# A two-unit attention step with one unit ahead of the third score, the last sums of h2 in two column parts, and own places for the last output tile's operands

**Trace summary.** How to read it: one execution, slowest core, us unless ns; L and a number is a source line. 1 busy time by engine, 2 the same in 40 slices (tenths; PEclk the granted TensorE clock), 3 DMA queues, 4 the chain that set the end, 5 groups by cost and what they waited for, 6 DMA issues and landing times.

```text
span 2884.4 us, 41710 instructions; the slowest of 8 cores (2875.0 to 2884.4 us)
## 1 busy us (share of the span) xinstructions
PE 2752.9 (95%) x14272; PEld 1317.6 (46%) x14272; DVE 1568.2 (54%) x2729; ACT 912.0 (32%) x1413; POOL 244.8 (8%) x363
## 2 busy tenths in 40 slices
PE   5999999999998899989999999999999999999995
PEld 3455555555544444434444444444444444444442
DVE  5434344444444467766666666666666752265544
ACT  3433344343333211233333333333333430052111
POOL 0100000000000000001111111111111100001222
PEclk9999999999999999999999999999999999999997
DMA  8531231131104254322222222222221465558996
GB/s 235 121 64 29 36 54 34 32 55 32 34 18 77 97 197 177 137 63 61 61 61 61 61 61 61 61 61 61 61 61 46 141 219 186 187 162 253 277 277 205
DMA packets 108651, 301.23 MB, mean 104 GB/s; under 512 B 44832, under 2 KB 45216, under 8 KB 102304
## 3 DMA queue, kind: packets, MB, share of 16 engines
q0 software_dynamic: 38512, 141.15, 20.3%
q1 hardware_dynamic: 69936, 157.42, 17.4%
HBM read 241.48 MB, written 90.70 MB: 115 GB/s over the span
## 4 chain that ended last, share of the span: by engine, by line
PE 86%; DMA 6%; DVE 3%; issue 2%; ACT 2%; SPq 0%; POOL 0%; DVEq 0%; ACTq 0%; POOLq 0%
PE ps L1603 35%; PE ps L1503 15%; PE ps L1668 14%; PE ps L1512 7%; PE ps L1582 6%; PE ps L1551 2%; PE ps L1562 2%; DMA ZZ<-zs 2%; DMA CF<-x 1%; DMA out<-YF 1%; PE ps L1536 1%; ACT PR L1292 1%; PE ps L1539 1%; PE ps L1537 1%; PE ps L1594 1%
## 5 line engine op out<-in xcount | busy, mean ns | idle before, releaser
L1603 PE MATMUL ps<-AT,WS 128*128 128x512 bf16 x2816 | 640.2, 381 | 6.4 <-DVE FX L951 6.1
L1668 PE MATMUL ps<-SL,ZZ 128*128 128x512 bf16 x2464 | 539.7, 382 | 17.1 <-DVE SL L1026 8.9
L1603 PE MATMUL ps<-HD,WS 128*128 128x512 bf16 x2112 | 484.8, 379 | 1.9 <-DVE XO L866 1.9
L1503 PE MATMUL ps<-AT,WQK 128*128 128x512 bf16 x2048 | 462.6, 379 | 0.0
L1603 PEld LDWEIGHTS ps<-AT,WS 128*128 128x128 bf16 x2816 | 275.8, 98 | 341.6 <-issue 11.4
L1668 PEld LDWEIGHTS ps<-SL,ZZ 128*128 128x128 bf16 x2464 | 241.8, 98 | 314.8 <-issue 29.1
L1603 PEld LDWEIGHTS ps<-HD,WS 128*128 128x128 bf16 x2112 | 206.3, 98 | 252.2 <-issue 3.2
L1503 PEld LDWEIGHTS ps<-AT,WQK 128*128 128x128 bf16 x2048 | 196.7, 98 | 217.0 <-issue 0.2
L817 DVE TENSOR_REDUCE STT<-ps 128x1 f32<-128x640 f32 (+4 forms) x256 | 177.9, 735 | 185.5 <-PE ps L1539 137.3
L837 DVE COPY PT<-ps 128x1024 bf16<-128x1024 bf16 (+2 forms) x176 | 96.4, 578 | 318.0 <-PE ps L1551 317.9
L1512 PE MATMUL ps<-WV,AT 128*128 128x512 bf16 x1024 | 234.2, 383 | 0.4 <-DMA WV<-wl 0.4
(11 more groups left out here) (147 smaller groups left out, 2730.1 us busy)
## 6 DMA issues: line engine op xcount, KB each, us to landing
ZZ<-zs SPq DMA_DIRECT2D x90, 704.0 KB, 5.9
zs<-ZS POOLq DMA_DIRECT2D x44, 640.0 KB, 5.6
WR<-wgu SPq DMA_DIRECT2D x44, 512.0 KB, 3.5
CF<-x SPq DMA_DIRECT2D x16, 1024.0 KB, 11.9
WQK<-wl POOLq DMA_DIRECT2D x32, 512.0 KB, 5.3
XO<-x SPq DMA_DIRECT2D x16, 1024.0 KB, 5.4
x1s<-XO POOLq DMA_DIRECT2D x16, 1024.0 KB, 4.7
zs<-ZB POOLq DMA_DIRECT2D x88, 128.0 KB, 2.6
```

What stands on the lines that cost most here:

```text
L1503: ins = e.matmul(o, w[:, k * P:(k + 1) * P], h1T(k, q * 512, 512), start=(k == 0), stop=(k == NKE - 1))
L1603: ins = e.matmul(bank(u, b), wset(n, w, k), moving(p, m, k), start=(k == 0 and m not in "547"), stop=(k == 7), skip_group_check=True)
L1668: return e.matmul(dbank(n, m), ZZ[ZSLOT[n, m]][:, k * P:(k + 1) * P], SL[k][:, s:s + 512], start=start, stop=stop, skip_group_check=True)
```

**Timings so far.**

- time, median of 3 runs: 2889.88 us (2888.03 to 2892.55)
- profiled execution: its time, its span: 2885.93 us, 2884.4 us
- PE busy / DVE / ACT / POOL: 2752.9 / 1568.2 / 912.0 / 244.8 us
- PE busy in 200 to 830 us, of 630: 617.66 us
- PE busy in 830 to 970 us, of 140: 120.54 us
- PE busy in 1215 to 1262 us, of 47: 35.06 us, granted clock 0.89
- PE busy in 1262 to 2272 us, of 1010: 1010.00 us
- one Q/K/V unit in the attention stage: 16 matmuls, 3.45 us from the start of the first to the next work
- last matmuls end, last store is issued: 2852.4 us, 2871.4 us

**Computes.**

```python
def _sliding_window_attn(q, k, v, window):        # B, H, S, d; window 512
    ...
    scores = jnp.einsum('bhnid,bhnjd->bhnij', qc, kc) * scale
    ...
    band = (j >= i) & (j <= i + C)
    ...
    probs = jax.nn.softmax(scores, axis=-1)
    out = jnp.einsum('bhnij,bhnjd->bhnid', probs, vc)
    return out.reshape(B, H, S, d)

def _qlinear(x, wq, scale):
    W = (wq.astype(jnp.float32) - ZERO_POINT) * scale[:, None]
    return jnp.einsum('bsd,hd->bsh', x, W)

def reference(x, w_qkv, w_out, wq_gate, s_gate, wq_up, s_up, wq_down, s_down):
    ...
    x = x + _layernorm(_L0_attn_ref(_layernorm(x), w_qkv, w_out))
    x = x + _layernorm(_L0_ffn_ref(_layernorm(x), wq_gate, s_gate, wq_up, s_up, wq_down, s_down))
    return x
```

**Modification.** Three parts. (1) In an attention step of two units, one now stands ahead of scores 2 and 3 (before: none ahead, one after them, one behind the transposes); in a step of four or more the middle group is larger; of three it stays. (2) The sums of h2's second half (p = 1) are made in a part of 384 columns, which doesn't need the last tile, and one of 128; the first three of them stand behind unit 0 of the gate/up stage, the rest inside unit 1. Weight set 1 is converted ahead of the last tile's rstd and summed in the output stage, the last tile's transposes stand ahead of unit 1's wait for it, and ScalarE copies them out ahead of unit 0's gates. (3) The last output tile's y has a place of its own (YL), its loads are issued as the products that use these places end, its right half is stored by SyncE's queue, and the final operations of the last two tiles stand behind the last product's sums and statistics.

```diff
--- before.py
+++ after.py
@@ -89,7 +89,7 @@
         n = len(mine)
-        cut = [n // 3, 2 * n // 3 if n > 1 else n]
+        cut = [1, max(1, n - 1)] if n > 1 else [0, n]
         out += [("sc", h, c, 0), ("sc", h, c, 1)]
@@ -294,6 +294,7 @@
         XL23 = placed("XL23", 1024, F32, 16896)
+        YL = placed("YL", 1024, F32, 0)
         YF = [placed(f"YF{i}", 512, F32, at) for i, at in enumerate((30720, 179968, 95232, 210688))]
@@ -376,6 +377,7 @@
         y_ld, xt_ld, x01_ld, xl_ld = sems("y_ld", 4), sems("xt_ld", 2), sem("x01_ld"), sems("xl_ld", 2)
+        yl_ld, ol_w = sem("yl_ld"), sem("ol_w")
         f_va, f_lv, f_rs, f_nm, f_x = sem("f_va"), sem("f_lv"), sem("f_rs"), sem("f_nm"), sem("f_x")
@@ -527,6 +529,9 @@
             sync_down(e)
+            e.wait_ge(o_rdy, 46)
+            e.dma_start(out_d[rows(dn_tiles(15)[1]), 1024:2048], XL23[:]).then_inc(ol_w, 16)
+            e.wait_ge(ol_w, 16)
 
@@ -715,28 +720,30 @@
                     i = 2 * (n - 8) + t
-                    if i == 14:
-                        e.wait_ge(d_mm, dn_mm(n, 4))
-                        pool_x01(e, 15)
                     if i < 14:
...
                         pool_x01(e, i + 1)
-                    e.wait_ge(o_rdy, 3 * i + 1)
-                    e.dma_start(out_d[rows(dn_tiles(n)[t]), 1024:2048], xt(i)[:]).then_inc(xt_w[t], 16)
+                    if i < 15:
+                        e.wait_ge(o_rdy, 3 * i + 1)
+                        e.dma_start(out_d[rows(dn_tiles(n)[t]), 1024:2048], xt(i)[:]).then_inc(xt_w[t], 16)
                     for b in range(2):
                         e.wait_ge(o_rdy, 3 * i + 2 + b)
-                        e.dma_start(out_d[rows(dn_tiles(n)[t]), 512 * b:512 * b + 512], YF[2 * t + b][:]
+                        e.dma_start(out_d[rows(dn_tiles(n)[t]), 512 * b:512 * b + 512], yf(i, b)
                                     ).then_inc(yf_w[2 * t + b], 16)
-                    if n + 1 < NDN:
-                        if i != 13:
-                            e.wait_ge(xt_w[t], 16 * (n - 7))
-                            pool_xt(e, n + 1, t)
+                    if i < 13:
+                        e.wait_ge(xt_w[t], 16 * (n - 7))
+                        pool_xt(e, n + 1, t)
+                        if i == 12:
+                            e.wait_ge(d_mm, dn_mm(15, 5))
+                            pool_xt(e, 15, 1)
                         pool_y(e, n + 1, t)
-                    if i == 13:
-                        e.wait_ge(d_mm, dn_mm(15, 5))
-                        pool_xt(e, 15, 1)
-            for t in range(2):
-                e.wait_ge(xt_w[t], 16 * 8)
+                    elif i == 13:
+                        e.wait_ge(d_mm, dn_mm(15, 4))
+                        pool_x01(e, 15)
+                        e.wait_ge(d_mm, dn_mm(15, 7))
+                        e.dma_start(YL[:], y_d[rows(dn_tiles(15)[1]), 0:1024]).then_inc(yl_ld, 16)
+            e.wait_ge(xt_w[0], 16 * 8)
+            e.wait_ge(xt_w[1], 16 * 7)
             for b in range(4):
@@ -746,6 +753,10 @@
             return XL01 if i == 15 else X01
+
+        def yf(i, b):
+
+            return YL[:, 512 * b:512 * b + 512] if i == 15 else YF[2 * (i % 2) + b][:]
 
@@ -852,6 +863,8 @@
                         dve_wsum(e, 0, i)
+            for i in range(1, 5):
+                dve_wsum(e, 1, i)
 
@@ -860,6 +873,8 @@
             dve_aggr(e, c, 0, y_va)
+            if st == NST - 1:
+                dve_wsum(e, 1, 0)
             e.wait_ge(y_rs, st + 1)
@@ -881,27 +896,30 @@
 
-        def dve_hsum(e, p, n):
+        def dve_hsum(e, p, n, part=0):
+
 
             i = HSUMS[n]
-            b11, b12, b21, b22 = (hblk(p, q) for q in ((0, 0), (0, 1), (1, 0), (1, 1)))
+            lo, w = (0, 512) if p == 0 else ((0, 384), (384, 128))[part]
+            b11, b12, b21, b22 = (hblk(p, q, lo, w) for q in ((0, 0), (0, 1), (1, 0), (1, 1)))
+            done = 5 * p + 5 * part
             if n == 0:
-                e.wait_ge(h2_ev, 8 * p + 8)
+                e.wait_ge(h2_ev, 8 if p == 0 else 15 + part)
                 if p == 1:
...
             if i == 0:
-                e.tensor_tensor(hd(p, 0), b11, b22, ALU.add).then_inc(hx_rdy, 1)
+                e.tensor_tensor(hd(p, 0, lo, w), b11, b22, ALU.add).then_inc(hx_rdy, 1)
             elif i == 1:
-                e.tensor_tensor(hd(p, 1), b11, b12, ALU.add).then_inc(hx_rdy, 1)
+                e.tensor_tensor(hd(p, 1, lo, w), b11, b12, ALU.add).then_inc(hx_rdy, 1)
             elif i == 2:
-                e.wait_ge(hx_rdy, 5 * p + 1)
+                e.wait_ge(hx_rdy, done + 1)
                 e.tensor_tensor(b12, b12, b22, ALU.subtract).then_inc(hx_rdy, 1)
             elif i == 3:
-                e.tensor_tensor(hd(p, 2), b21, b22, ALU.add).then_inc(hx_rdy, 1)
+                e.tensor_tensor(hd(p, 2, lo, w), b21, b22, ALU.add).then_inc(hx_rdy, 1)
             else:
-                e.wait_ge(hx_rdy, 5 * p + 4)
+                e.wait_ge(hx_rdy, done + 4)
                 e.tensor_tensor(b21, b21, b11, ALU.subtract).then_inc(hx_rdy, 1)
@@ -988,19 +1006,19 @@
             new = {0: 2 * j + 1, 1: 2 * j + 2, 2: 2 * j + 2, 3: 2 * j + 3}[r]
+            if u == 0 and k == 5:
+                for i in range(3):
+                    dve_hsum(e, 1, i, 0)
             if u == 1 and k < 5:
-                dve_hsum(e, 1, k)
+                for i in ((3,), (4, 5), (6, 7), (8,), (9,))[k]:
+                    dve_hsum(e, 1, i % 5, i // 5)
             if u == NUNIT - 4 and k in (2, 4):
...
                 dve_dsum(e, 4 + k // 2 if k < 5 else 7)
-            if new == 1:
-                if k in (2, 3, 4):
-                    for i in ((0, 1), (2, 3), (4,))[k - 2]:
-                        dve_wsum(e, 1, i)
-            elif new < NHT:
+            if 1 < new < NHT:
                 if u % 2:
@@ -1042,6 +1060,7 @@
             dve_final_stats(e, NDN - 1, 1)
+            dve_final(e, NDN - 1, 0)
             dve_final(e, NDN - 1, 1)
@@ -1136,7 +1155,6 @@
                 dve_final_stats(e, n, 0)
-                dve_final(e, n, 0)
             e.wait_ge(d_mm, dn_mm(n, 6))
@@ -1214,8 +1232,11 @@
                 if b < 2:
-                    e.wait_ge(y_ld[2 * t + b], 16 * (n - 7))
-                    y = out = YF[2 * t + b][:]
+                    if i < 15:
+                        e.wait_ge(y_ld[2 * t + b], 16 * (n - 7))
+                    else:
+                        e.wait_ge(yl_ld, 16)
+                    y = out = yf(i, b)
                     x = x01(i)[:, 512 * b:512 * b + 512]
@@ -1310,6 +1331,9 @@
                     act_h2(e, st)
+                if st == NST - 2:
+                    e.wait_ge(proj_mm, 4 * NST)
+                    act_wset(e, 1)
 
@@ -1357,10 +1381,8 @@
             e.wait_ge(c_sg, 32)
-            e.wait_ge(proj_mm, 4 * NST)
-            act_wset(e, 1)
+            act_h2(e, NST - 1)
             act_gate(e, 0)
-            act_h2(e, NST - 1)
             for u in range(1, NUNIT):
@@ -1426,20 +1448,27 @@
                     act_final(e, n - 1, 1)
+            act_final_rstd(e, NDN - 1, 0)
+            act_final_rstd(e, NDN - 1, 1)
             act_final(e, NDN - 1, 0)
...
 
+        def act_final_rstd(e, n, t):
+            i = 2 * (n - 8) + t
+            if i >= 2:
+                e.wait_ge(f_x, 4 * (i - 1))
+            act_rstd(e, LN[f"f{t}"], f_va, f_lv, f_rs, i + 1)
+
         def act_final(e, n, t):
             c, i = LN[f"f{t}"], 2 * (n - 8) + t
-            if i >= 2:
-                e.wait_ge(f_x, 4 * (i - 1))
-            act_rstd(e, c, f_va, f_lv, f_rs, i + 1)
+            if n < NDN - 1:
+                act_final_rstd(e, n, t)
             e.wait_ge(f_nm, i + 1)
...
             for b in range(2):
-                y = YF[2 * t + b][:]
+                y = yf(i, b)
                 e.wait_ge(f_x, 4 * i + 3 + b)
@@ -1608,17 +1637,18 @@
                 n, p = u // 2, u % 4 // 2
+                if u == 1:
+                    pe_h2(e, NST - 1)
                 e.wait_ge(ws_rdy, 2 * (u // 4) + u % 2 + 1)
...
                 elif u == 1:
-                    pe_h2(e, NST - 1)
                     e.wait_ge(x1p, 64)
                 elif u == 2:
-                    e.wait_ge(hx_rdy, 7)
+                    e.wait_ge(hx_rdy, 12)
                 elif u == 3:
-                    e.wait_ge(hx_rdy, 10)
+                    e.wait_ge(hx_rdy, 15)
                 done = z_rdy if u % 2 else f_g
@@ -1635,12 +1665,12 @@
                 elif u == 2:
-                    e.wait_ge(hx_rdy, 8)
+                    e.wait_ge(hx_rdy, 13)
                 pe_product(e, u, "1", "s1", 2)
...
                 if u == 2:
-                    e.wait_ge(hx_rdy, 10)
+                    e.wait_ge(hx_rdy, 15)
                 e.wait_ge(f_w, u + 1)
```

**Outcome.** Faster: a run takes 1.3% less time than it did.

The changed kernel takes 2854.61 us (median of 4 runs, 2850.89 to 2856.67), the kernel before in the same runs 2891.22 us. The ratio is 0.9873, with a 95% interval of 0.9856 to 0.9891: 36.6 us less, between 31.5 and 41.6 us.

A forecast was written before the change was run, and what follows sets the result against it. TensorE is busy nearly without a break outside three places, so its idle time there counts: attention heads -15, gate/up start -6, tail -7, together -28 us, giving 2862 us, range 2856 to 2869; faster 0.97, same 0.02, slower 0.01.

The forecast's parts named there:

- Where the waits are: Attention heads: scores 2 and 3 each wait for an exponential; 30 waits in 15 two-unit steps whose chunk isn't 0.
- That nothing new would wait there: Attention steps: after score 3, some 4.8 us of unit and transposes still cover the last exponential's about 2.6 us.
- Their price, 15 us: Attention heads: one unit (3.45 us) ahead of score 2 removes all 30 waits, 15.0 us in total.
- Start of the gate/up stage, 6 us: Gate/up start, waits of 1.9, 3.9 and 6.1 us: the product starting at 1261 comes about 6 us earlier.
- the first grew from 1.9 to 3.05 us as forecast: Gate/up start: weight set 1 converted ahead of the last rstd makes the first wait about 1 us longer.
- the forecast had kept 2.7: Gate/up start: of the 6.1 us wait about 2.7 us stay in another place, as VectorE still has all its sums.
- What was only named as a risk: Gate/up start: the longer first gap drops the clock; with other setbacks, 2890 us or a little more; slower 0.01.
- Tail, 7 us: Tail: last loads go out near 2850, land near 2858; both tiles' operations end near 2862 instead of 2869.5, -7 us.
- The last statistics came as early as predicted: Tail: the last statistics come near 2855.2 instead of 2858.5.
- The order of the final operations, half of the argument: Tail: the last product's sum stands behind the first final tile, at 2855.8 though TensorE ended at 2852.4.

**Why the prediction was right in direction and missed in size.**

**The main cause of the gain is the attention stage.** An attention step computes four score products (0 to 3), each followed by an exponential on ScalarE. In the steps with two projection units nothing long stood between scores 0 and 1 and scores 2 and 3, so TensorE waited for these exponentials; one unit moved into that place hides them. The stage went from 837.3 to 814.9 us, 22.4 of the 36.6 us, and with this one line changed alone the kernel was 24 us faster (ratio 0.9917, 0.9897 to 0.9937) with the same 815 us in the stage.

**Where the waits are: right in kind, miscounted.** The prediction took them to lie in the 15 two-unit steps with a chunk other than the first, two in each, and steps with three units to be unchanged. The two traces, laid step by step, give 20.6 us in just these 15 steps, 1.6 us in the eight two-unit steps of the first chunk, which it had left out, and less than 0.1 us in all the rest. But the 30 waits that it had counted, between 250 and 1500 us, only happen to be as many. Two of them (0.9 us) lie in the last step, which has no unit, and are still there; two that belong to the 15 steps (1.9 us) come ahead of 250 us. The recorded idle time of the 15 steps is 16.0 us and not 15.0.

**That nothing new would wait there: right.** After the change 0.9 us of waits for an exponential is left in the whole kernel, that of the last step, and the wait for the copy of the last unit's Q or K stays at 6.5 us.

**Their price, 15 us: the step that failed.** It was read from the recorded idle time. That is a lower bound. A 256-column score matmul is recorded with 0.27 us although in a stream the next one starts after 0.11 us; ahead of a wait the last 0.16 us of its record could have been the next matmul's, and count as busy. 16.0 us and 30 x 0.163 = 4.9 us make 20.9, against 20.6 measured; in one late step it fits to the hundredth (1.41 us of idle time, 0.33 us hidden, 1.74 us gained), and in 13 of the 15 steps to 0.01 us, once the small changes of their other waits are counted. The other two gained 0.1 us less each. So of the 7.4 us by which the stage beat the forecast, about 4.6 are hidden time, 1.0 is the miscount and 1.6 the steps of the first chunk.

**Start of the gate/up stage, 6 us: right, measured 6.4** (1080.2 to 1073.8 us; this part alone: 1073.6 us, ratio 0.9973). The waits of 3.9 and 6.1 us went, the first grew from 1.9 to 3.05 us as forecast, and new ones of 1.2, 1.0 and 1.8 us came, 4.0 in all where the forecast had kept 2.7. What was only named as a risk came too: behind the 3.05 us wait TensorE ran at its lower level (1.2 GHz) for a while on seven of the eight cores, while behind the 1.9 us wait before it had kept 2.4 GHz. With the last tile's rstd no longer held up by the weight conversion, the wait was 1.93 us, the clock stayed, and the stage came to its stride another 2.1 us sooner. So the forecast of 6 came out in part by luck, since what it left out has opposite signs: this loss and the longer new waits on one side, and on the other the half clock behind the old 6.1 us wait, which went as well (the ten products behind it took 18.9 us, the ten behind the wait that now comes last 17.3, core 0).

**Tail, 7 us: right in kind, too large; measured 4.2** (32.8 to 28.6 us from the start of the last matmul to the end; this part alone, on the four cores 0 to 3, 32.7 to 28.5 us). The last statistics came as early as predicted. The step that failed is the landing of the last tile's loads some 5 to 6 us after the last matmul: on the slowest core y landed 13.94 us after it was issued (12.5 to 16.8 us on the others) and 11.7 us after the last matmul's end. 3.5 MB of other loads and stores had been issued in the 6.4 us before it, and the DMA engines' busy share was 0.89 to 1.07 until it landed. The forecast summed VectorE's operations and let the transfers run beside each other for nothing. That this backlog is what delays y is read from these rows; no run varied it. The order of the final operations, half of the argument, is worth nothing measurable: put back with the early loads kept, the tail took 28.6 us.

**The sum.** The terms were -15, -6 and -7, measured -22.4, -6.4 and -4.2: -33.0 instead of -28. The time fell by 36.6 us (31.5 to 41.6), below the stated range of 2856 to 2869 by 1.4 us. Alone the three parts took 24, 7.8 and 2.3 us off the time. The stages of the two profiled executions do not show the whole 36.6 us: with a down stage that was 1.7 us longer they are 31.3 us shorter together, and the two executions are 29.8 us apart (2885.93 and 2856.17 us), while the interval starts at 31.5. What lies between is not assigned. The range was too narrow on the side of more gain: every idle time had been taken as exact.

**What to carry to other kernels.**

Price a removed TensorE wait from start to start: take the distance between the starts of two like instructions in a step with the wait and in one without it (here 12.71 us before against 10.97 after the change), not the recorded idle time, which leaves out 0.16 us per wait. Count the waits step by step: a count over a stretch of time came out at the expected 30 here and still held two wrong ones and lacked two. Where a chain across engines has a fixed latency, first look whether work that is independent stands anywhere in the same step: steps with three units had one in that place and no such wait, the ones with two had none there and waited. Ahead of moving work in front of a short serial chain (here a 4 us conversion ahead of an rstd), ask whether half of it would do, and in a tail count the bytes on the way before the operations.

**What the runs showed of the hardware.**

- The clock. A 1.93 us gap at the start of the gate/up stage left 2.4 GHz untouched on all eight cores; a gap of 3.05 us at the same place was followed by 1.2 GHz on seven of them, which cost 1.3 to 3.0 us by core, and by no loss on the eighth. In two other kernels with the same 3.05 us gap (the start of the stage changed alone; the changed kernel with the old order of the last final operations) six and five of the eight cores fell to 1.2 GHz. So the gap's length alone doesn't decide it, and what does stays open. Granted clock, DMA and busy times of core 0 of the changed kernel, then of core 1 of the one whose rstd isn't held up (stretch, length, busy times of PE, PEld, DVE, ACT, POOL, clock, DMA share, GB/s):

```profile
1202.00:1205.00 3.00, 3.00 (x8) 1.08 (x8) 3.00 (x7) 0.00 (x0) 0.53 (x1) 0.50 0.31 131
1205.00:1210.00 5.00, 4.95 (x18) 1.92 (x18) 4.53 (x8) 0.50 (x2) 0.00 (x0) 0.72 0.46 152
```

```profile
1202.00:1205.00 3.00, 2.63 (x13) 1.24 (x14) 3.00 (x7) 0.35 (x1) 0.53 (x1) 1.00 0.20 82
1205.00:1210.00 5.00, 5.00 (x25) 2.29 (x24) 4.53 (x9) 0.50 (x2) 0.00 (x0) 1.00 0.47 166
```

- Without the half clock the eight cores agree in this stretch to 0.03 us (39.21 to 39.24 us); in the changed kernel they spread over 2.2 us (40.36 to 42.58 us), by how long the clock stayed low: over the 8 us behind the 3.05 us gap the granted clock is 0.62 to 0.83 on the seven cores and 1.00 on the eighth.
- The DMA engines in the tail of the changed kernel, core 0, from the issue of the stores and the last loads until y lands (same columns):

```profile
2823.00:2825.00 2.00, 2.00 (x11) 0.94 (x10) 1.68 (x3) 0.13 (x1) 1.86 (x5) 1.00 1.00 168
2825.00:2829.00 4.00, 2.67 (x13) 0.99 (x11) 1.87 (x4) 0.50 (x2) 0.90 (x2) 1.00 1.07 138
2829.00:2833.00 4.00, 0.00 (x0) 0.00 (x0) 3.03 (x7) 0.93 (x3) 0.00 (x0) 0.94 0.89 279
2833.00:2837.00 4.00, 0.00 (x0) 0.00 (x0) 2.37 (x6) 2.10 (x3) 0.86 (x2) 0.50 1.02 417
2837.00:2841.00 4.00, 0.00 (x0) 0.00 (x0) 2.04 (x3) 1.84 (x3) 0.77 (x2) 0.50 0.99 404
```

  A busy share near 1 does not mean a full rate: for 6 us it goes with 138 to 168 GB/s, and only later with 404 to 417. The packets with data are of 4 KB in both, so their size is not the reason; why the first part is so slow was not tried and stays open. The Trainium skill, DMA: Bandwidth & Descriptors, "Specifications", puts the ceiling of the fabric at 435 GB/s and the limit of the HBM for one core at about 358 GB/s; the later two rows lie between the two, near the first and above the second, and whether other cores still moved data at that moment was not looked at.
